# A three-part transformer block with routed experts: finished rows stored through the sync engine's DMA queue instead of GpSimd's

## The edit

In the first part the stores of finished rows are issued by the sync engine, in its loop of loads: after the loads of tile i it issues the store of tile i - 6, and the last six after the loop. GpSimd no longer issues them. The third part is as before.

```diff
+STORE_BEHIND = 6
...
+            def store_rows(i):
+                sp.wait_ge(s_rows, i + 1)
+                sp.dma_start(k.done[i * TILE:(i + 1) * TILE, :].rearrange("(p q) d -> p (q d)", q=TQ),
+                             rows_out[:, i % RING_OUT, :, :].rearrange("p q d -> p (q d)")).then_inc(s_back[i % RING_OUT], 16)
+
...
                     if later and end == NTILES and i % 3 == 0:
                         dst, src = later.pop(0)
                         sp.dma_start(dst, src).then_inc(later_in, 16)
+                    if out is None and i >= STORE_BEHIND:
+                        store_rows(i - STORE_BEHIND)
+                    if out is None and i == end - 1 < NTILES - 1 and i + 1 >= STORE_BEHIND:
+                        store_rows(i + 1 - STORE_BEHIND)
                 first = end
+            if out is None:
+                for i in range(NTILES - STORE_BEHIND, NTILES):
+                    store_rows(i)
             for i in range(RING_OUT):
                 sp.wait_ge(s_back[i], back_count(i))
...
-            def store_rows(i):
-
-                pool.wait_ge(s_rows, i + 1)
-                g.dma_start(k.done[i * TILE:(i + 1) * TILE, :].rearrange("(p q) d -> p (q d)", q=TQ),
-                            rows_out[:, i % RING_OUT, :, :].rearrange("p q d -> p (q d)")).then_inc(s_back[i % RING_OUT], 16)
-
...
-                if out is None and t >= join:
-                    store_rows(t - join)
             if loads:
                 k.make_attention_constants(nc, pool, zeroed)
             if out is None:
-                for i in range(with_rows - 1, NTILES):
-                    store_rows(i)
                 for i in range(RING_OUT):
                     pool.wait_ge(s_back[i], back_count(i))
```

## The program it belongs to

```python
def _L0_ffn_ref(x, rw1, rb1, rw2, rb2, we1, be1, we2, be2):
    xt = x.reshape(b * t, d)
    logits = jax.nn.silu(xt @ rw1 + rb1) @ rw2 + rb2
    _, idx = jax.lax.top_k(logits, K)                    # K = 2
    mask = jnp.zeros((n, E), bool).at[jnp.arange(n)[:, None], idx].set(True)
    w = jax.nn.softmax(jnp.where(mask, logits, -jnp.inf), axis=1)
    h = jax.nn.silu(jnp.einsum('nd,edh->enh', xt, we1) + be1[:, None, :])
    eo = jnp.einsum('enh,ehd->end', h, we2) + be2[:, None, :]
    y = xt + jnp.einsum('ne,end->nd', w, eo)
    return y.reshape(b, t, d)
...
x = x + 0.5 * _L0_ffn_ref(_layernorm(x, axis=-1), ...)   # first part
x = x + _L0_attn_ref(_layernorm(x, axis=-1), ...)        # second part
x = x + 0.5 * _L0_ffn_ref(_layernorm(x, axis=-1), ...)   # third part
```

## The kernel as it stood

| | us |
|---|---|
| time, median of 3 runs | 1955.82 (1950.89 to 1957.73) |
| the profiled execution: its own time / its span | 1958.97 / 1957.3 |
| GpSimd's 39 stores: first and last start | 167.2 to 446.2 |
| one store on GpSimd: min / median / max | 0.539 / 0.615 / 0.769 |
| a store from its issue by GpSimd to its landing (256 KB) | 2.3 / 2.6 / 4.9 |
| an SP load of 256 KB of the input, issue to landing, median | 3.8 |
| SP's loads of weights and of rows, issue to landing, median | 5.1 and 4.5 |
| first gather of the attention part | 449.4 |

### One profiled run, no edit

One profiled execution on the slowest core, in us unless ns is written; L12 is line 12 of the kernel. 1 busy time (PEld: TensorE's weight loads), 2 busy tenths in 40 slices (PEclk: granted clock), 3 DMA queues, 4 the chain that ended last, 5 costly groups with the idle time before them and its releaser, 6 DMA issues. The chain is left out here.

```text
span 1957.3 us, 36566 instructions
## 1 busy us (share of the span) xinstructions
PE 1694.5 (87%) x12528; PEld 1379.0 (70%) x12528; DVE 1508.0 (77%) x4382; ACT 1069.7 (55%) x1937; POOL 964.5 (49%) x1010
## 2 busy tenths in 40 slices
PE   4347799994999999999999999999999957799990
PEld 2235677783788887887877887787787745688870
DVE  7667797774788888888888888888887636688884
ACT  2125577773555556555565555656556424577770
POOL 4766611015544465555546546555553324566661
PEclk9998999997999999999999999999999977899995
DMA  7554567651000010000001001000100005476757
GB/s 247 188 211 135 192 241 257 247 208 28 12 9 10 8 22 18 11 19 19 13 16 22 16 12 21 18 13 18 20 13 10 13 12 186 172 250 239 246 185 271
DMA packets 90513, 188.16 MB, mean 96 GB/s; under 512 B 14893, under 2 KB 52442, under 8 KB 79322
## 3 DMA queue, kind: packets, MB, share of 16 engines
q1 hardware_dynamic: 43434, 126.93, 18.9%
q0 software_dynamic: 33840, 46.17, 8.9%
q10 hardware_dynamic: 13056, 12.72, 1.9%
HBM read 131.08 MB, written 54.69 MB: 95 GB/s over the span
## 5 line engine op out<-in xcount | busy, mean ns | idle before, releaser
L569 ACT ACTIVATE f_hid<-f_up_ps,f_w 128x512 f32<-128x512 f32 x312 | 213.1, 688 | 174.1 <-PE f_up_ps L433 135.1
L1652 POOL TENSOR_TENSOR at_sc<-at_sc 128x512 f32<-128x512 f32 x128 | 199.7, 1560 | 153.7 <-DVE at_qk L1748 149.1
L1748 DVE SCALAR_TENSOR_TENSOR at_qk<-at_exps,at_relus 128x512 f32<-128x512 f32 x256 | 173.7, 690 | 101.2 <-ACT at_relus L1554 95.5
L1756 DVE TENSOR_TENSOR at_sc<-at_s_ps,mask 128x384 f32<-128x384 f32 x512 | 251.0, 546 | 0.5 <-PE at_s_ps L1377 0.5
L974 DVE TENSOR_TENSOR f_hid_lo<-f_hid,f_hid_hi 128x512 fp32r<-128x512 f32 x312 | 209.5, 688 | 13.6 <-ACT f_hid_hi L576 4.1
L2064 POOL DMA_INDIRECT x<-finished_rows,slot x120 | 196.9, 1640 | 31.2 <-issue 29.2
L690 POOL DMA_INDIRECT expert_rows<-f_rows_out,f_dest x156 | 164.6, 1055 | 93.7 <-DVE f_rows_out L1002 56.7
L1618 ACT ACTIVATE raw<-at_num_ps 128x512 f32<-128x512 f32 x128 | 76.2, 595 | 229.5 <-PE at_num_ps L1414 205.6
L672 POOL DMA_INDIRECT sent_rows<-f_xn,slot x144 | 147.7, 1026 | 70.2 <-issue 40.8
L1374 PE MATMUL at_s_ps<-at_qk 64*128 64x256 f32 x1024 | 170.7, 410 | 5.2 <-DVE at_sc L1756 5.2
L1553 ACT ACTIVATE at_exps<-at_proj_ps 128x512 f32<-128x512 f32 x253 | 152.4, 602 | 37.8 <-PE at_proj_ps L1352 29.6
(11 more groups left out here) (349 smaller groups left out, 4765.0 us busy)
## 6 DMA issues: line engine op xcount, KB each, us to landing
f_w<-split_weights SPq DMA_DIRECT2D x78, 1028.0 KB, 5.1
f_got<-sent_rows SPq DMA_DIRECT2D x78, 264.0 KB, 4.5
finished_rows<-f_rows_out POOLq DMA_DIRECT2D x39, 256.0 KB, 2.6
split_weights<-f_split SPq DMA_DIRECT2D x8, 1024.0 KB
sent_rows<-f_pads ACTq DMA_DIRECT2D x16, 264.0 KB
x<-in_L_attn_x SPq DMA_DIRECT2D x16, 256.0 KB, 3.8
raw<-in_L_ffn_we SPq DMA_DIRECT2D x16, 256.0 KB
out_x<-x ACTq DMA_DIRECT2D x16, 256.0 KB, 4.5
```

Of the source, the lines that this page charges most:

```text
L569: A(hid[:, c, :], up_bank(n)[:, :], ACT.Silu, bias=w[:, i % RING_W, 4 * HID + c:4 * HID + c + 1].bitcast(FP32)).then_inc(s_silu, 1)
L1652: g.tensor_tensor(sc[:, n % RING_SC, :, 3, :], sc[:, n % RING_SC, :, 1, :], sc[:, n % RING_SC, :, 2, :], ALU.add).then_inc(s_sum, 1)
L1748: stt(full, exps[:, p % 2, :], 1.0, relus[:, p % 2, :], ALU.min, ALU.add).then_inc(s_phi, 1)
L1756: last = tt(flat(sc[:, (n // 2) % RING_SC, 2 * (n % 2) + half, 0:3, :]), s_ps[2 * (n % 2) + half][:, 0:3 * P], flat(mask[:, :, :]), ALU.mult)
```

## Measured

Run time stayed within half a per cent, up by 0.35%.

The changed kernel took 1964.87 us (median of 42 runs, 1957.37 to 1974.89) against 1957.62 us (median of 42 runs of the kernel before, 1950.63 to 1969.53). The ratio is 1.0035, with a 95% interval of 1.0023 to 1.0046. The forecast was 1955 us within 1948 to 1961, with a chance of 0.11 for slower.

A forecast was written before the change was run, and what follows sets the result against it. The prediction took TensorE to bound the kernel where the change acts, with GpSimd idle there. From 1955.8 us it took 2 us off for row waits and added 1 us for the last store: about 1955 us, range 1948 to 1961.

The forecast's parts named there:

- nothing of GpSimd's 24 us lies on the path: Expert-tile and routing stages: GpSimd's 39 stores, about 0.615 us each, hide in its idle time, so removing them gains nothing.
- the base: Whole kernel before the change: the starting time of 1955.8 us to which the forecast's terms were added.
- The stores do run in time through SP: SP's loop: rows are there at issue, VectorE needs the buffer more than a tile later; a 3 to 5 us landing fits.
- The rows came no later: TensorE's waits for rows: stores queue behind loads instead of beside them, sparing 2 us of 4.0 us.
- The last store: Between the end of the rows and the first gather: through SP about 4.4 us instead of 3.45, so 1 us more.
- The one for slower: SP's queue: stores delay the next loads, rows 0.3 us later for 25 to 30 tiles, about 1963 us; slower by over 0.3%: 0.11.
- The one for faster: Routing stage: GpSimd's stores disturb VectorE or clock, about 1 us in each of six tiles, about 1949 us; over 0.3% faster: 0.22.

## Afterwards

### Why the prediction was wrong

**The main cause.** The change removed a GpSimd store that had stood between two series of 8 scatters, at 224.37 us. The 16 scatters of the last two routing tiles then ran in one row (213.55 to 234.38 us), and from some 222 us on TensorE's signals reached the other engines late: a product finished, by its record, at 223.47 us was read by ScalarE at 236.56, and TensorE was busy 4.53 us of the 18 from 222 to 240 us, not 12.83. The median time rose from 1957.62 to 1964.87 us. With that one store of 39 put back on GpSimd the kernel took 0.9999 (0.9978 to 1.0019) of the time before; with all stores on SP but the last 8 scatters started some 15 us later it took 0.9996 (0.9981 to 1.0011). These two were timed on another chip than the other edits, without the changed kernel beside them. The others compare on one chip: with the stores of tiles 0 to 5 on GpSimd and the other 33 on SP, the loads of weights for tiles 9 and 10 were 12.7 us apart and the first gather behind the last tile started at 444.89 us; the other way round they were 21.8 us apart, and the gather started at 455.59 us.

**The step that failed: "nothing of GpSimd's 24 us lies on the path".** The forecast took the 39 stores (0.615 us each) as a cost only, asked whether GpSimd has idle time to hide it, and gave their removal no effect on the path; it came out 7.25 us slower. It judged this by one row, at 186.5 us, where GpSimd waited 1.58 us for new slots behind the store. For that tile it is right: taking the store away only lengthens the wait, to 2.16 us. Behind the store at 224.37 us the next scatter, at 225.26, was preceded by 0.30 us of issue and no wait for slots; there the store was all that separated the two series. That scatters go with late signals could be seen in the trace before the change: VectorE waited 5.15 us, put down to "remote", for a product that TensorE had ended by its record at 206.69 us and signalled at 211.64, 1.3 us after the end of the last of 8 scatters. What the store was worth could not be seen there: in the changed kernel, without a store behind these 8, the wait was as long and ended at 211.70 us.

A smaller part of the miss is the base: the forecast started from 1955.8 us, the median of three runs, and 42 runs gave 1957.62.

**The steps that held.** The stores do run in time through SP: no tile of the later stage waited for a buffer, and from the load of tile 10 to that of tile 38 the changed kernel took 190.2 us against 191.6. The rows came no later: TensorE waited 3.1 us for them from 222 to 440 us, against 4.0, so 0.9 us less where 2 us were counted. The Trainium skill's page "DMA: Bandwidth & Descriptors" ("Issuing engines are not separate DMA queues") says that DMAs of all issuing engines end up interleaved on the same 16 DMA engines; by that, moving stores between queues gives them no other bandwidth, and this trace agrees as far as it goes: 188.16 MB in both, and the later stage at the same pace.

**The last store** was counted as 1 us slower and was 0.23 us faster: from the end of the rows (455.20 us) to the first gather (458.42) went 3.22 us, against 3.45. Its landing took 2.0 us; the forecast had used 3.8 us, the median of 256 KB loads of the input, where GpSimd's own stores of this size had landed in 2.6 us in the median.

**The rivals named.** The one for slower, rows arriving 0.3 us later for 25 to 30 tiles, gave about the right time (1963 us) for a cause that the trace rules out. The one for faster had the right place, GpSimd's work in the routing stage, and the wrong sign: it took the stores as what disturbs, and one of them was a relief from what disturbs.

**The rivals tested.** That SP's stores beside the scatters are the cause: with tiles 0 to 5 stored by nobody the idle stretch stayed (loads 9 and 10 of the weights 21.7 us apart, against 13.4 in the kernel before and 22.1 in the changed one) and the ratio was 1.0045 (1.0021 to 1.0068). That the cost lies in the stage of tiles alone: with tiles 0 to 5 stored by SP and the other 33 by GpSimd the ratio was 1.0034 (1.0017 to 1.0051), and the stretch was there.

**What stays open.** Why the store relieves more, by the traces, than a pause does: GpSimd writing constants for 0.91 us at the same place brought the loads from 22.1 to 19.4 us apart only, ratio 1.0017 (1.0000 to 1.0034), while the store, 0.61 us of GpSimd's time, brought 13.9 (on the other chip). And what exactly scatters hold up: the trace shows TensorE's signals late, not where they were. That a small part of the 0.35% lies elsewhere is not excluded: with all of tiles 0 to 5 back on GpSimd, and no idle stretch, the kernel still measured 1.0021 (1.0003 to 1.0038). And how much the changed kernel loses on the chip of the last two edits was not measured.

### What to carry to other kernels

Before work is taken off an engine because it hides in idle time, look at every place where it is issued, not at one: ask what stands before and behind it there, and what the engine will run without a break once it is gone. A series of indirect DMAs from GpSimd is not free for the others even when it is on nobody's list of waits; look where it runs beside work that waits for signals. Here a plain store between its two halves, or a later start of the second half, left no loss, and after a bare pause the slow stretch was only a little shorter. When a wait is put down to nobody ("remote") and recurs, look at what all the waits of this kind have running beside them before changing anything near it.

### What the runs showed of the hardware

- TensorE's signals can come late by many microseconds while GpSimd issues scatters back to back (one each 1.26 us, 128 rows of 528 bytes). With 16 in a row, groups that took 0.7 to 1.5 us before came 3 to 5 us apart, and the last five within 0.2 us, 2.2 us after the last scatter's end. In all eight kernels the burst began 0.9 to 2.3 us after the end of the last scatter. With 8 in a row the delays were up to 5 us (a product ended by its record at 206.69 us was signalled at 211.64).
- The record of a matmul ends long before its product can be used in such a stretch: 223.47 against 236.56 us. The Trainium skill's page "Perfetto Trace Analysis" ("Summary: the profiler window per engine type") says that for TensorE the end shown is an estimate and that the propagation of the semaphore lies outside of the window; this trace agrees that the two can be far apart, 13.1 us in this case, and does not show where in between the time went. Busy time of TensorE alone does not say when others may go on.
- Behind its wait of 11.65 us TensorE ran at its lower clock level (1.2 GHz): the granted clock was 0.77 at 222 to 240 us and 0.87 at 240 to 260, against 0.91 and 1.00 before, and the matmuls of 512 columns that started at 240.74 us came 0.43 to 0.56 us apart, against 0.23 in the same stage at the full clock.
